# Deformable convolution on one core: strips written out, two patch buffers, another opening, and ScalarE's two tap steps taken apart

### Which function is being tuned?

```python
x = x + conv(_gn(x), coarse, ...)
# conv:
coarse_up = resize(coarse, (B, H, W, Cc), 'bilinear')            # B,H,W,C = 4,64,64,256
attn = sigmoid(conv1x1(mean(fine), attend_w))
fine_cal = conv1x1(fine * (attn + 1.0), select_w)
om = conv3x3_same(conv1x1(concat([fine_cal, coarse_up * 2.0]), offset_w), om_w, om_b)
off, mask = om[..., :144], sigmoid(om[..., 144:])                # 8 groups, 9 taps
# deformable 3x3: bilinear samples of coarse_up at tap + offset, zero outside, times mask
val = bilinear(coarse_up, base + tap + off) * mask
aligned = einsum('bhwkc,kcf->bhwf', val, dcn_w) + dcn_b
return relu(aligned) + fine_cal
```

### What was edited?

1. ScalarE, VectorE and TensorE no longer loop: all strips are written out, with constants in place of registers. SyncE keeps short loops.
2. There are two `win` buffers, one for even and one for odd images. All 8 rows of the next image's first patch are loaded in one go after strip 11 of an image, signalled by a semaphore of their own.
3. The opening: the constants are loaded by ScalarE's queue, the 18 loads of the first strip's offsets are shared by two queues, and VectorE caps and multiplies the first half of strip 0 before it takes the positions of strip 1.
4. ScalarE's two tap steps are placed one by one: in a strip's first half after copy 1 (lengths) and copy 4 (slopes), in the second half after copy 4 (lengths) and copy 6 (slopes).
5. In a strip's second half VectorE takes the positions and distances of strip t+2 ahead of the cap of strip t+1's second half.

```diff
-        win_all = sb("win", [128, 2 * BLK * 128])
-        win = win_all[:].rearrange("p (j c) -> p j c", c=128)
+        win_both = [sb(f"win{i}", [128, 2 * BLK * 128]) for i in range(2)]
+        wins = [t[:].rearrange("p (j c) -> p j c", c=128) for t in win_both]
+        win_all, win = win_both[0], wins[0]
...
-        def tap_weights(act, q, chain, start):
+        def tap_lengths(q, chain):
 
             nc.scalar.activation(tap[q], tap[q], ACT.Abs).then_inc(chain, 1)
+
+        def tap_slopes(act, q, chain, start):
+
             act.wait_ge(chain, start + 1)
             nc.scalar.activation(tap[q], tap[q], ACT.Identity, bias=k34[:], scale=-0.5).then_inc(chain, 1)
...
+            LENGTHS_AT, SLOPES_AT = (0, 3), (3, 5)
...
             def loop(e, strips):
 
-                strips(0)
-                strips(1)
-                with e.Fori(2, ST // 2 - 1) as it:
-                    strips(it)
-                for it in range(ST // 2 - 1, ST // 2 + 2):
+                for it in range(ST // 2 + 2):
                     strips(it)
...
+                def whole_windows(b):
+
+                    w(sp, "sampled", 6 * SI * (b - 1))
+                    windows(b, b * (PADC * PADC * C), range(WIN), sems["win_whole"])
...
                     w(sp, "sampled", 6 * s)
-                    if turn is None:
-                        windows(at, range(2, WIN), sems["win_first"])
-                        h(sp, "win_first", 16 * 12 * (b + 1))
-                        windows(at, range(0, 2), sems["win_ready"])
-                    else:
-                        at = at + 2 * (i - turn) * (PADC * C)
+                    if turn is not None:
+                        at = b * (PADC * PADC * C) + 2 * (i - turn) * (PADC * C)
                         if not isinstance(at, int):
                             at = sp.snap(at)
-                        windows(at, range(2 * turn + 6, 2 * turn + 8), sems["win_ready"])
+                        windows(b, at, range(2 * turn + 6, 2 * turn + 8), sems["win_ready"])
...
-                load_offsets(sp, 0, True, sems["om_loaded"])
+                load_offsets(sp, 0, True, sems["om_loaded"], (0,))
...
+                whole_windows(0)
+                for b in range(B):
                     opening(b)
-                    with sp.Fori(1, 4) as m:
+                    with sp.Fori(1, 3) as m:
                         four(b, 4 * m)
-                opening(B - 1)
-                with sp.Fori(1, 3) as m:
-                    four(B - 1, 4 * m)
-                four(B - 1, 12)
+                    if b + 1 < B:
+                        whole_windows(b + 1)
+                    four(b, 12)
...
-                        if hx == 0 and i == 5:
-                            taps(t + 1, 1 - p, 0)
+                        if i == LENGTHS_AT[hx]:
+                            lengths(t + 1, 1 - p, hx)
+                        if i == SLOPES_AT[hx]:
+                            slopes(t + 1, 1 - p, hx)
...
                     if hx == 0:
                         if known(t + 2, 0, ST):
                             keep(t + 2, batch_no(t, 0, NT), bank_no(t, p, 0, NT))
-                        taps(t + 1, 1 - p, 1)
...
-                for s in range(2):
-                    keep(s, s, s)
+                load_offsets(act, 0, True, sems["om_loaded"], (1,))
+                load_weights(act)
+                act.wait_ge(consts, CONSTS)
+                keep(0, 0, 0)
                 for hx in range(2):
-                    taps(0, 0, hx)
+                    lengths(0, 0, hx)
+                    slopes(0, 0, hx)
+                keep(1, 1, 1)
                 loop(act, by_strip(slot))
...
                     else:
-                        cap(t + 1, 1 - p, 1)
                         locate(t + 2, p)
                         measure(t + 2, p, 0)
+                        cap(t + 1, 1 - p, 1)
...
                 for hx in range(2):
                     measure(0, 0, hx)
+                cap(0, 0, 0)
+                products(0, 0, 0)
+                for d in range(3):
+                    third(0, 0, 0, d)
+                cap(0, 0, 1)
                 dve.wait_ge(sems["dist_ready"], 4)
                 locate(1, 1)
                 dve.wait_ge(sems["pchain"], 2 * NPOS)
                 measure(1, 1, 0)
-                for hx in range(2):
-                    cap(0, 0, hx)
-                products(0, 0, 0)
-                for d in range(3):
-                    third(0, 0, 0, d)
                 loop(dve, by_strip(slot))
...
-                            w(pe, "win_ready", loaded)
+                            w(pe, "win_whole", 16 * 16 * (s // SI + 1))
+                            w(pe, "win_ready", 64 * (s // SI * (SI - 1) + s % SI))
...
             def _(sp):
-                load_constants(sp)
                 choose(sp, fast_sp, gen_sp)
...
             def _(act):
-                act.wait_ge(consts, CONSTS)
-                load_weights(act)
+                load_constants(act)
                 act.wait_ge(const_set, 1)
                 choose(act, fast_act, gen_act)
```

More of the change, by code:

```diff
@@ L978, in sample_and_project, with load_constants @@
         TABLES = 5
-        def load_constants(sp):
+        def load_constants(e):
             by_row = coords_d.rearrange("(j r c) n -> r j c n", j=BLK, r=4)
             for r in range(4):
-                sp.dma_start(coords[32 * r:32 * r + 32], by_row[r]).then_inc(consts, 16)
-            sp.dma_start(ident[:], ident_d).then_inc(consts, 16)
+                e.dma_start(coords[32 * r:32 * r + 32], by_row[r]).then_inc(consts, 16)
+            e.dma_start(ident[:], ident_d).then_inc(consts, 16)
             with nc.allow_non_contiguous_dma(reason="256 bias values, once"):
-                sp.dma_start(bias[:], dcn_b.rearrange("(h p) -> p h", p=128)).then_inc(consts, 16)
+                e.dma_start(bias[:], dcn_b.rearrange("(h p) -> p h", p=128)).then_inc(consts, 16)
         def keep_tables(dve):
@@ L1016, in sample_and_project, with load_offsets @@
         OM_LOADS = 2 * NK
-        def load_offsets(e, s, shifted, signal):
+        def load_offsets(e, s, shifted, signal, halves=range(2)):
             at = (s // SI) * ((NOM * HP - SI * 4) * HP) + s * (4 * HP)
@@ L1026, in load_offsets @@
                 c = TAPC * (k % 5)
-                for hx in range(2):
+                for hx in halves:
                     src = bass.AP(tensor=om_d.tensor,
@@ L1126, in bank_of, with sample_blocks @@
             return vb[u][v % 2][:, 0:NK * 4 * m].rearrange("p (k y x) -> p k y x", k=NK, y=4)
-        def sample_blocks(half, v, window):
+        def sample_blocks(half, v, window, win):
             for j in range(*THIRDS[v]):
@@ L1160, in fast @@
             names = ("om_loaded masked pchain coef_ready dist_ready achain capped products batched tb_out based "
-                     "win_first win_ready sampled kept_near kept_far cleared sides entered crossed ready projected finished "
+                     "win_whole win_ready sampled kept_near kept_far cleared sides entered crossed ready projected finished "
                      "r_ready summed turned ob_out out_stored duplicated").split()
@@ L1221, in duplicate_rows, with windows @@
                                      ).then_inc(sems["duplicated"], 16)
-                def windows(at, rows, signal):
+                def windows(b, at, rows, signal):
                     for a in rows:
@@ L1228, in windows @@
                                           ap=[[C, WIN], [2 * C, 2 * BLK], [1, 128]])
-                            sp.dma_start(win[part:part + WIN], src).then_inc(signal, 16)
+                            sp.dma_start(wins[b % 2][part:part + WIN], src).then_inc(signal, 16)
+                def whole_windows(b):
+                    w(sp, "sampled", 6 * SI * (b - 1))
+                    windows(b, b * (PADC * PADC * C), range(WIN), sems["win_whole"])
                 def strip(b, i, turn):
@@ L1234, in strip @@
                     p = 0 if turn is None else turn % 2
-                    at = b * (PADC * PADC * C)
                     w(sp, "sampled", 6 * s)
-                    if turn is None:
-                        windows(at, range(2, WIN), sems["win_first"])
-                        h(sp, "win_first", 16 * 12 * (b + 1))
-                        windows(at, range(0, 2), sems["win_ready"])
-                    else:
-                        at = at + 2 * (i - turn) * (PADC * C)
+                    if turn is not None:
+                        at = b * (PADC * PADC * C) + 2 * (i - turn) * (PADC * C)
                         if not isinstance(at, int):
                             at = sp.snap(at)
-                        windows(at, range(2 * turn + 6, 2 * turn + 8), sems["win_ready"])
+                        windows(b, at, range(2 * turn + 6, 2 * turn + 8), sems["win_ready"])
                     if known(s - 2, 0, ST):
@@ L1279, in four @@
                         strip(b, first + i, i)
-                opening(0)
```

(41 more changed lines are left out.)

### Where does the old version spend its time?

The page is one execution under the profiler, slowest core; times in us unless marked ns, Lnnn a source line. Parts: engine busy times, 40 slices in busy tenths (PEclk is TensorE's granted clock), DMA queues, the critical chain, the costliest instruction groups (busy, mean ns, idle before and its releaser), DMA issues.

```text
span 3215.5 us, 90885 instructions
## 1 busy us (share of the span) xinstructions
PE 3030.1 (94%) x33906; PEld 2633.8 (82%) x33906; DVE 2518.1 (78%) x4299; ACT 1519.0 (47%) x2787; POOL 335.7 (10%) x445
## 2 busy tenths in 40 slices
PE   7799999999999828999998999998999998999999
PEld 7689999989999826888887888887888887888887
DVE  5448888878888849888886888887888886888881
ACT  0122222222222116666665666665666665666662
POOL 2000000000000001111111111111111111111110
PEclk9889999999999959999999999999999999999999
DMA  6333244324434232233223232223223223222221
GB/s 212 103 109 64 54 69 64 60 43 64 60 51 50 31 62 45 56 65 63 54 62 60 61 58 62 62 55 69 54 62 66 54 61 61 61 55 65 62 60 50
DMA packets 452627, 207.13 MB, mean 64 GB/s; under 512 B 230820, under 2 KB 447540, under 8 KB 452276
## 3 DMA queue, kind: packets, MB, share of 16 engines
q1 hardware_dynamic: 426112, 161.74, 28.6%
q10 hardware_dynamic: 21724, 26.37, 2.5%
q0 software_dynamic: 4608, 16.78, 1.4%
HBM read 104.86 MB, written 55.23 MB: 50 GB/s over the span
## 4 chain that ended last, share of the span: by engine, by line
PE 52%; ACT 6%; issue 3%; DVE 1%; ACTq 1%; SPq 1%; DMA 0%; POOL 0%; POOLq 0%; DVEq 0%
PE eb L1556 29%; PE tb L1114 15%; PE vb L1136 6%; ACT taps_all L1085 2%; ACT res L1143 2%; ACT wtT L1119 1%; ACT om L1041 1%; PE eb L1149 1%; PE tb L1036 1%; ACT mask L1050 1%; ACTq L1007 1%; DVE wt L1108 0%; SPq L1031 0%; DMA rt<-r_d 0%; DMA om_s<-om_d 0%
## 5 line engine op out<-in xcount | busy, mean ns | idle before, releaser
L1556 PE MATMUL eb<-val,wd 128*128 128x256 f32 (+1 forms) x4680 | 1219.1, 384 | 0.0
L1119 ACT COPY wtT<-tb 128x512 f32<-128x512 f32 x1152 | 663.6, 588 | 607.8 <-PE tb L1114 606.3
L1556 PEld LDWEIGHTS eb<-val,wd 128*128 128x128 f32 x4680 | 794.6, 190 | 121.2 <-issue 57.3
L1108 DVE TENSOR_TENSOR wt<-taps_all 128x768 f32<-128x768 f32 x768 | 731.7, 994 | 10.4 <-PE tb L1114 2.1
L1114 PE MATMUL tb<-ident,wt 128*128 128x128 f32 x4608 | 700.2, 275 | 34.6 <-ACT wtT L1119 18.8
L1114 PEld LDWEIGHTS tb<-ident,wt 128*128 128x128 f32 x4608 | 560.8, 141 | 178.2 <-ACT wtT L1119 59.3
L548 PE MATMUL conv<-fine,wf 128*108 128x256 f32 x4608 | 593.1, 289 | 14.5 <-DVE omT L879 14.5
L548 PEld LDWEIGHTS conv<-fine,wf 128*108 128x108 f32 x4608 | 572.4, 173 | 30.5 <-issue 30.5
L1136 PE MATMUL vb<-wtT,win 64*32 64x144 f32 x16384 | 318.4, 289 | 39.7 <-issue 33.3
L1489 DVE COPY val<-vb 128x432 f32<-128x432 f32 (+1 forms) x384 | 212.7, 554 | 143.4 <-PE vb L1136 143.0
L1136 PEld LDWEIGHTS vb<-wtT,win 64*32 64x32 f32 x16384 | 241.9, 106 | 83.3 <-issue 83.3
(11 more groups left out here) (138 smaller groups left out, 2320.7 us busy)
## 6 DMA issues: line engine op xcount, KB each, us to landing
val<-val SPq DMA_DIRECT2D x128, 396.0 KB, 3.8
win<-cpad SPq DMA_DIRECT2D x304, 64.0 KB
om_s<-om_d SPq DMA_DIRECT2D x1152, 12.0 KB
chunk<-in_x SPq DMA_DIRECT2D x32, 512.0 KB, 6.0
xchunk<-in_x SPq DMA_DIRECT2D x32, 512.0 KB, 3.9
r_d<-r POOLq DMA_DIRECT2D x32, 512.0 KB, 3.2
rt<-r_d SPq DMA_DIRECT2D x63, 256.0 KB, 4.9
out<-ot ACTq DMA_DIRECT2D x63, 256.0 KB, 2.2
```

Source lines behind the costliest of these rows:

```text
L1108: return nc.vector.tensor_tensor(wt[b][:, PER * d:PER * (d + 1), WQ * u:WQ * (u + 1)].rearrange("p k (a b) -> p k a b", a=WIN), of_rows(0) ...
L1119: return nc.scalar.copy(dst, src) if e == "act" else nc.vector.tensor_copy(dst, src)
L1556: done = nc.tensor.matmul(eb[q][:, 256 * fo:256 * fo + rows], wd[:, half, k, 128 * fo:128 * fo + 128], val[:, half, k, at:at + rows // W, ...
```

### How fast was the old version?

| | before |
|---|---|
| median of 3 runs | 3216.22 us (3210.22 to 3219.1) |
| the profiled execution, its span | 3217.3 us, 3215.5 us |
| PE, PEld busy | 3030.1 us (94%), 2633.8 us (82%) |
| DVE, ACT, POOL busy | 2518.1 us (78%), 1519.0 us (47%), 335.7 us (10%) |
| 1150 to 1200 us | PE busy 2.62 us, granted clock 0.50 |
| 1200 to 1250 us | PE busy 37.81 us, DVE 48.02 us, clock 0.86 |
| 1700 to 1720 us (strip 16, a new image) | PE busy 14.91 us, clock 0.77 |
| 1740 to 2100 us (steady strips) | PE busy 357.09 us, DVE 305.04, ACT 231.40, clock 1.00 |
| DMA queues of instructions, whole span | 91 + 91 packets, 1.49 + 0.75 MB |

### Faster or slower?

Faster: a run takes 2.6% less time than it did.

| | before | after |
|---|---|---|
| median | 3213.3 us (3210.22 to 3219.1, 4 runs) | 3126.7 us (3126.26 to 3138.78, 4 runs) |
| profiled execution, span | 3215.5 us | 3125.2 us |
| PE busy, 1740 to 2100 us | 357.09 us | 360.00 us |
| 1150 to 1200 us | PE 2.62 us, DVE 21.02 us | PE 12.89 us, DVE 33.96 us |
| largest code queue (16 KB packets) | 91 packets, 1.49 MB | 275 packets, 4.51 MB |

The ratio is 0.9737, 95% interval 0.9709 to 0.9766: 86.6 us less by the medians, 90.3 us by the spans of the two profiled executions.

A forecast was written before the change was run, and what follows sets the result against it. From about 1250 us TensorE was taken to bound the kernel. Image changes 39, steady strips 25, opening 9 and writing out 0 sum to 73 us, 3216 - 73 = 3143 us; predicted 3145 us, range 3118 to 3176.

The forecast's parts named there:

- the one for the image changes: At new images: loading the patch early in another buffer removes TensorE's three waits (33.3 us) and low clock, about 39 us.
- the one for the steady strips: In steady strips: one ScalarE tap step between two copies fits the two banks' slack, 0.4 us for 62 strips, 25 us.
- the one for the opening: Before the steady strips: first transposes some 5 us earlier, first weights by more, partly given back; 9 us at the end.
- TensorE bounds the strips: From about 1250 us TensorE is busy 357 of 360 us; only its waits or a later opening change the end.
- The mechanism forecast: In steady strips: two tap steps stand before the copy freeing the bank, making 0.98 us of projection matmuls 1.37 us.
- the other pair: In steady strips: ScalarE's other two tap steps cost TensorE about 0.1 to 0.2 us.
- off the path: In steady strips: VectorE's own waits for the tap steps, and its new order, do not change the end.
- Writing out: All strips without loops: the removed branches cost TensorE nothing visible, and written-out strips show no code stalls; 0 us.
- The strongest way to slower: Code fetched anew every strip starves TensorE by 1.5 us or more, 96 us in all, about 3239 us; slower 0.05.

### Why was the prediction right, and where it was not?

**Faster, inside the range.** The forecast was 3145 us, in 3118 to 3176; the median is 3126.7 us, 86.6 us less than before where 73 us were forecast. The direction held. Of the three terms, the one for the image changes held, the one for the steady strips was mis-sized, and the one for the opening came near with part of its reasons wrong.

**What bounds the kernel.** It was said that TensorE bounds the strips, and only its waits can change the end. That held: TensorE is busy 357 of 360 us before and 360.0 of 360 us after, and 79 of the 90.3 us between the profiled executions lie where TensorE waited for ScalarE's copies (41 us) or for a patch (38 us), counted with the matmuls that were slower behind these waits.

**The main cause: ScalarE's tap steps one by one (step missed in its size: 25 us forecast, 41 us measured).** An ordinary strip fell from 30.37 to 29.67 us, 0.70 us for each of 59 strips. The change of ScalarE's steps and of VectorE's order alone, in the kernel before with its loops, gives just this step of 29.67 us (3177.5 us against 3215.6 us). The kernel after with the steps back to back, and VectorE's new order kept, goes to 30.42 us a strip and takes 3180.4 us, so neither the new order alone nor the written-out strips give the gain. The mechanism forecast, a copy that comes too late to free one of two PSUM banks, is right. Timeline of ScalarE and of the weight loads in the kernel before:

```profile
1821.48 1.17 ACT L1085 ACTIVATE taps_all<-taps_all 128x1152 f32<-128x1152 f32 x1
...
1822.68 1.26 ACT L1087 ACTIVATE taps_all<-taps_all,k 128x1152 f32<-128x1152 f32 x1
...
1823.84 1.06 ACT L1119 COPY wtT<-tb 128x512 f32<-128x512 f32 x2
1824.46 0.42 PEld L1114 LDWEIGHTS tb<-ident,wt 128*128 128x128 f32 x4 [0.43 <-ACT wtT L1119]
...
1827.35 1.16 ACT L1085 ACTIVATE taps_all<-taps_all 128x1152 f32<-128x1152 f32 x1
...
1828.54 1.27 ACT L1087 ACTIVATE taps_all<-taps_all,k 128x1152 f32<-128x1152 f32 x1
...
1829.71 0.81 ACT L1143 ACTIVATE res<-eb,bias 128x256 f32<-128x256 f32 x2
1830.42 1.07 ACT L1119 COPY wtT<-tb 128x512 f32<-128x512 f32 x2
1831.06 0.42 PEld L1114 LDWEIGHTS tb<-ident,wt 128*128 128x128 f32 x4 [0.64 <-ACT wtT L1119]
```

Both pairs of steps are followed by two copies back to back, the sign of a backlog, and both times the weight load of the next transposes waited. Set beside the strip of after, matmul group by group, the first pair costs 0.19 + 0.06 us and the second 0.40 + 0.06 us, where the two ReLUs (`res<-eb`) come on top: 0.71 us. The forecast had only the 0.40 us in its sum. It named 0.1 to 0.2 us for the other pair and then left it out, and it did not see the 0.06 us by which the late transposes themselves are stretched. The row that shows both places is the weight load's. PEld's waits in the kernel before, 1740 to 2100 us:

```profile
PEld tb L1114 <- ACT wtT L1119: 12.8, 24, 0.6
```

That is two waits in each of 12 strips, where PE's own row has one of 0.24 us. Its 1.07 us a strip is more than the 0.70 us lost, since a weight load can be late without its matmul being so: the row shows the places, not the price.

**VectorE's order (step wrong).** The forecast put it off the path. With the old order put back alone in the kernel after, it took 3157.6 us in one run, 31 us more. The tap steps apart need the distances earlier and deliver the slopes later; with the old order VectorE waited 2.7 us a strip for slopes and ScalarE 3.0 us for distances. So "off the path" holds while the tap steps stand together (30.42 us a strip with the old order and with the new one, loops written out), but not once they stand apart.

**Image changes (right: 39 us forecast, 38 us measured).** The three image changes took 12.6, 11.9 and 13.4 us more than an ordinary strip before, and nothing after. With one patch buffer put back alone, the three took 40.2 us more than ordinary strips, of which 34.0 us are waits; behind the waits comes TensorE's low clock. In the kernel before TensorE was idle for 11.08 us until 1705.09 us, the granted clock from 1705 to 1708.2 us was 0.50, and the 96 sampling matmuls there took 3.13 us where they take 1.73 us at full clock: they ran at the lower level of 1.2 GHz, the steady strips at 2.4 GHz. The page "TensorE: Matmul & The Clock Gate" of the Trainium skill, section "What's actually happening", has these two levels as well.

**Opening (near in size: 9 us forecast, 11 us measured; one of its reasons was missing).** The forecast had earlier offsets, and earlier weights that are given back in part. Counted from the flag that ends the stage before, the first finished strip comes 10.6 us earlier. The transposes of the first offsets start after 18.5 us instead of 27.9 us: 5.8 us because SyncE starts these loads earlier (it had spent 5.0 us on issuing the constants), the other 3.6 us at the sharing of the loads. VectorE's old order in the opening, put back alone, brought the first weights 12.2 us later but the first finished strip only 4.1 us later: most is given back, as forecast. The traces show where. In the kernel after ScalarE's tap step for the next strip stands behind its first copy; it waited 8.87 us for distances that VectorE had put off, and with it waited the copies, so that the fourth batch was transposed only 3.3 us earlier than with the old order. What the forecast did not have is the patch: with one patch buffer and its loads in two parts put back, the first sampling waited 5.7 us for the patch and took 3.13 us instead of 1.73 us, at a granted clock of 0.50. The first finished strip came 7.8 us later, counted from the flag. Without the load in one go most of the 10.6 us would be gone, and that 9 us came so near is in part luck. The Trainium skill, in "DMA: Bandwidth & Descriptors", section "Issuing engines are not separate DMA queues", says that starting transfers on several engines saves only the time of issuing them. This trace agrees in size: the 9 loads moved away from SyncE took it about 5.3 us to issue (54 in 31.85 us), and 3.6 us came back.

**Writing out (right: 0 forecast).** The kernel before with only its loops written out took 3220.1 us against 3214.1 us, ratio 1.0018 (1.0008 to 1.0029): it gives nothing, and costs a little. The strongest way to slower was code that starves TensorE. It came to at most 0.05 us a strip there (30.42 against 30.37 us), and to nothing between the two kernels with 29.67 us. The Trainium skill, in "Runtime: NRT & Kernel Launch", section "Instruction fetch mechanics", says that code comes in blocks of 16 KiB and that crossing one is mostly hidden; the trace agrees, with 39 packets of 16,384 bytes from 1740 to 2100 us and TensorE busy all the time. By the same section a taken branch stalls when its target lies outside the two pages held. No run here shows that of TensorE's loop: with it and without it the step is 29.67 us.

**Not forecast: the early patch loads have little room.** They sit in SyncE's queue ahead of the loads of strip 12. In three variants of the kernel after, each with slightly other timing, strip 12 took 3.7 to 6.9 us more; the sampling that waited started 1.1 to 1.8 us behind the group's last packet. In after it starts 1.8 us behind it, with no wait shown, so at most some 0.7 us are to spare. That these loads are the cause is inferred from the packets and from a transfer behind them for which GpSimd waited 11.5 us; no run moved them. Single longer strips of after (3.7 us in all, most of it 0.9 and 1.8 us at two strips near the end) are unexplained.

### What carries over to other kernels?

Where two PSUM banks pass from TensorE to ScalarE, the length of one uninterrupted piece of other work between two copies matters, not ScalarE's load (64% here): 2.4 us in one piece cost 0.25 us at one place and, with 0.8 us of ReLUs behind it, 0.46 us at the other; the same work in pieces of 1.2 us cost nothing. Look for such stalls in the weight loads' waits as well as in the matmuls', count every place, and take the price from the distance of the matmuls. When a wait is put down to an engine that had long been done, look for the copy or the transfer that ended then. When one engine's steps move, its partners' order may have to move along, even if they were off the path before; and in the opening a step that waits for the next strip's data can hold back this strip's copies. A bulk load that is put early may do better behind the small loads that are wanted next than ahead of them; that was not tested.

### What did the runs show of the hardware?

- TensorE's loop, two strips written out in its body, ran from 1740 to 2100 us with no packet on the 16 KB code queue; written out, the same stretch has 38 or 39 packets. The time of a strip was the same 29.67 us (30.37 against 30.42 us with the tap steps together).
- Several kernels repeat a strip within 0.01 us over dozens of strips, so that a step of 0.24 us a strip can be read from a single profile.
- A wait of 3.0 us in ScalarE's chain reached TensorE as 0.24 us a strip, while 2.4 us of work in one piece at two other places reached it as 0.25 and 0.46 us. Here it counted more where a delay fell than how long it was.
